# Waiting for the next PSUM bank ahead of a function's last product, and a new order of work, in a fused graph network

### What does this kernel compute?

```python
# x: (128 graphs, 128 nodes, 256 features); adj: (128, 128), shared by all graphs
x = _layernorm(x + _L0_gnn_ref(x, ...))   # A: masked attention, 8 heads, projection, then o + ln(o)
x = _layernorm(x + _L1_gnn_ref(x, ...))   # B: masked attention with biases, 8 heads
x = _layernorm(x + _L2_gnn_ref(x, ...))   # C: norm_adj @ (x @ weight) + bias
x = _layernorm(x + _L3_gnn_ref(x, ...))   # D: max over relu(pre) of products with adj

# attention, A and B alike
q, k, v = x @ Wq, x @ Wk, x @ Wv
attn = softmax(q @ k.T * scale + mask)
o = (attn @ v) @ Wo
```

### What was edited?

Three things change. First, `take_bank` no longer waits for the bank that it takes. The wait is a function of its own, `reserve_bank`, which each function calls right before its last product, for the bank that the next function will take.

```diff
                 n = len(ring_uses)
                 ring_uses[what, u, part] = n
+                return bank(what, u, part), bank_filled[n % RING_BANKS]
+
+            def reserve_bank():
+
+                n = len(ring_uses)
                 if n >= RING_BANKS:
                     pe.wait_ge(bank_emptied[n % RING_BANKS], n // RING_BANKS)
-                return bank(what, u, part), bank_filled[n % RING_BANKS]
...
                     for n, (w, x, c) in enumerate(terms):
                         if part == 0 and oc == 0 and n == 2 * FC:
                             pe.wait_ge(*emptied("xT", u))
+                        if oc == FC - 1 and n == len(terms) - 1:
+                            reserve_bank()
                         last = mm(to[:, oc * NB * P:(oc + 1) * NB * P], w[:, c, cols], x[:, c, :],
                                   start=(n == 0), stop=(n == len(terms) - 1))
```

```diff
                 if n == 0:
-                    pe.wait_ge(*emptied("q", u))
                     pe.wait_ge(*emptied("k", u))
...
                 to, done = take_bank("o", u, part)
-                pe.wait_ge(*emptied("v", u))
...
             def invert(u, b):
-                for g in range(GROUPS):
-                    dve.wait_ge(exp_done[g], NB * u + b + 1)
+                dve.wait_ge(exp_done[last_exps[u, b]], NB * u + b + 1)
```

Third, the lists of TensorE, ScalarE, VectorE and GpSimd have a new order, in the start, the step and the end. The calls are the same, but some stand in another step: `add_resid` and `statistics` of C one step later, `output` of B one step earlier. TensorE's step before and after:

```diff
             def step(u):
+                if is_unit(u - 5, "B"): pool_product(u - 5)
+                if is_unit(u, "A"): project(u, 0, "q")
                 if is_unit(u, "B"): project(u, 0, "q")
+                if is_unit(u, "B"): project(u, 1, "k")
                 if is_unit(u, "A"): project(u, 1, "k")
                 if is_unit(u, "B"): project_v(u)
-                if is_unit(u, "B"): project(u, 1, "k")
+                if is_unit(u, "B"): score_mask(u)
+                if is_unit(u - 1, "A"): probs_transpose(u - 1, 0)
+                if is_unit(u - 1, "A"): probs_transpose(u - 1, 1)
                 if is_unit(u, "A"): project_v(u)
                 if is_unit(u, "A"): score_mask(u)
-                if is_unit(u - 2, "B"): output(u - 2)
...
                 if is_unit(u - 1, "A"): values(u - 1)
+                if is_unit(u - 1, "B"): values(u - 1)
+                if is_unit(u + 1, "A"): transpose_input(u + 1)
                 if is_unit(u - 2, "B"): mix(u - 2)
-                if is_unit(u + 1, "A"): project(u + 1, 0, "q")
-                if is_unit(u - 5, "B"): pool_product(u - 5)
+                if is_unit(u + 1, "B"): transpose_input(u + 1)
                 if is_unit(u - 3, "B"): convolve(u - 3)
-                if is_unit(u - 1, "B"): values(u - 1)
+                if is_unit(u - 1, "B"): output(u - 1)
                 if is_unit(u - 1, "A"): output(u - 1)
```

More of the change, by code:

```diff
@@ L368, in project_v @@
                     for n, (x, w, c) in enumerate(terms):
+                        if b == NB - 1 and n == len(terms) - 1:
+                            reserve_bank()
                         last = mm(to[:, b * D:(b + 1) * D], x[:, c, b * P:(b + 1) * P],
@@ L418, in values @@
                             h, at = c * GROUPS + g, (c * NB + b) * P
+                            if b == graphs(u, part)[-1] and h == HEADS - 1:
+                                reserve_bank()
                             last = mm(to[g * HD:(g + 1) * HD, at:at + P], v[u % 2][:, b, h * HD:(h + 1) * HD],
@@ L430, in by_features @@
                             pe.wait_ge(*lo_ready)
+                        if b == graphs(u, part)[-1] and n == len(terms) - 1:
+                            reserve_bank()
                         last = mm(to[:, b * D:(b + 1) * D], x[:, c, b, :], w[:, c, :],
@@ L468, in mix @@
                         at = (c * NB + b) * P
+                        if c == FC - 1 and b == graphs(u, part)[-1]:
+                            reserve_bank()
                         last = mm(to[:, at:at + P], x_in("C", p)[:, b, c * P:(c + 1) * P], norm_adj_T[:],
@@ L492, in _ @@
             transpose_input(0)
+            score_mask(0)
             project(0, 0, "q")
             project(0, 1, "k")
-            score_mask(0)
-            score(0, 0)
+            project_v(0)
+            transpose_input(1)
             score(0, 1)
             score(0, 2)
-            transpose_input(1)
+            score(0, 0)
             score(0, 3)
             spread_columns()
+            project(1, 0, "q")
             transpose_graph()
-            project_v(0)
             project(1, 1, "k")
-            project(1, 0, "q")
             project_v(1)
             probs_transpose(0, 0)
-            transpose_input(2)
             score_mask(1)
+            probs_transpose(0, 1)
             score(1, 0)
-            probs_transpose(0, 1)
+            score(1, 2)
             score(1, 1)
-            score(1, 2)
             score(1, 3)
@@ L517, in _ @@
             values(0)
+            transpose_input(2)
+            fold_bias()
+            output(0)
             project(2, 0, "q")
-            output(0)
             project(2, 1, "k")
@@ L783, in _ @@
             save_k(0)
+            save_q(0)
             input_hi(1)
+            save_v(0)
             save_columns()
-            exps(0, 0, 3)
             exps(0, 0, 1)
-            save_v(0)
-            exps(0, 0, 0)
-            exps(0, 1, 0)
             exps(0, 0, 2)
             exps(0, 1, 1)
+            exps(0, 0, 0)
+            save_q(1)
+            exps(0, 0, 3)
+            exps(0, 1, 2)
+            exps(0, 1, 0)
+            exps(0, 1, 3)
             save_k(1)
-            exps(0, 1, 3)
-            exps(0, 1, 2)
             seed_scores(1, 3)
-            save_q(1)
+            save_probs(0, 0)
+            save_v(1)
+            save_probs(0, 1)
             split_weights(BLOCKS_A, BLOCKS_A + 1)
[L799 to L802, removed]
             save_probs(0, 2)
             save_probs(0, 3)
+            exps(1, 0, 2)
+            heads_hi(0)
+            seed_scores(0, 3)
+            split_weights(BLOCKS_A + 1, BLOCKS_A + 2)
+            exps(1, 0, 1)
+            input_hi(2)
             exps(1, 0, 0)
-            heads_hi(0)
-            exps(1, 0, 1)
             exps(1, 0, 3)
-            exps(1, 0, 2)
+            exps(1, 1, 2)
+            exps(1, 1, 0)
             exps(1, 1, 1)
-            exps(1, 1, 0)
-            exps(1, 1, 2)
+            exps(1, 1, 3)
+            seed_scores(2, 3)
             save_q(2)
-            split_weights(BLOCKS_A + 1, BLOCKS_A + 2)
-            exps(1, 1, 3)
-            seed_scores(0, 3)
             save_k(2)
-            seed_scores(2, 3)
+            split_weights(BLOCKS_A + 2, BLOCKS_A + 3)
+            split_weights(BLOCKS_B, BLOCKS_B + 1)
             save_probs(1, 0)
             save_v(2)
-            split_weights(BLOCKS_A + 2, BLOCKS_A + 3)
             save_probs(1, 1)
@@ L839, in step @@
                 if is_unit(u - 6, "B"): pool_rectify(u - 6)
                 if is_unit(u - 1, "A"): exps(u - 1, 1, 2)
+                if is_unit(u - 1, "A"): exps(u - 1, 1, 0)
+                if is_unit(u - 1, "B"): exps(u - 1, 1, 1)
+                if is_unit(u - 5, "B"): save_pooled(u - 5)
+                if is_unit(u - 1, "A"): exps(u - 1, 1, 1)
+                if is_unit(u - 1, "A"): exps(u - 1, 1, 3)
+                if is_unit(u - 1, "B"): exps(u - 1, 1, 2)
+                if is_unit(u, "A"): save_k(u)
@@ L857, in step @@
                 if is_unit(u - 1, "A"): save_probs(u - 1, 2)
                 if is_unit(u - 1, "A"): save_probs(u - 1, 3)
+                if is_unit(u, "B"): exps(u, 0, 2)
+                if is_unit(u - 1, "A"): heads_hi(u - 1)
+                if is_unit(u, "B"): exps(u, 0, 1)
+                if is_unit(u + 1, "A"): input_hi(u + 1)
+                if is_unit(u - 1, "B"): heads_hi(u - 1)
+                if is_unit(u - 2, "B"): mix_hi(u - 2)
+                if is_unit(u, "B"): exps(u, 0, 0)
@@ L1132, in _ @@
             input_lo(0)
+            make_masks()
             split_weights(0, 1)
             split_weights(1, 2)
-            make_masks()
+            split_weights(2, 3)
             scale_graph()
-            split_weights(2, 3)
-            row_max(0, 3)
+            split_weights(3, 4)
             row_max(0, 1)
+            row_max(0, 2)
             input_lo(1)
             row_max(0, 0)
+            row_max(0, 3)
             save_graph()
-            row_max(0, 2)
-            split_weights(3, 4)
             invert(0, 0)
             invert(0, 1)
-            input_lo(2)
-            row_max(1, 0)
-            row_max(1, 3)
-            row_max(1, 1)
-            row_max(1, 2)
-            heads_lo(0)
-            split_weights(BLOCKS_A, BLOCKS_A + 1)
+            row_max(1, 2)
+            row_max(1, 3)
+            row_max(1, 0)
+            split_weights(BLOCKS_A, BLOCKS_A + 1)
+            row_max(1, 1)
+            heads_lo(0)
+            save_folded()
+            input_lo(2)
+            split_weights(BLOCKS_A + 1, BLOCKS_A + 2)
             invert(1, 0)
@@ L1164, in _ @@
```

(43 more changed lines are left out.)

301 lines of the change are left out of this document (127 added, 174 removed).

### What does the profiler show before the change?

One profiled execution on the slowest core, in us unless ns is written; L12 is line 12 of the kernel. 1 busy time (PEld: TensorE's weight loads), 2 busy tenths in 40 slices (PEclk: granted clock), 3 DMA queues, 4 the chain that ended last, 5 costly groups with the idle time before them and its releaser, 6 DMA issues.

```text
span 242.4 us, 6593 instructions; the slowest of 8 cores (239.9 to 242.5 us)
## 1 busy us (share of the span) xinstructions
PE 217.5 (90%) x2354; PEld 188.1 (78%) x2354; DVE 197.5 (81%) x510; ACT 201.0 (83%) x743; POOL 149.6 (62%) x159
## 2 busy tenths in 40 slices
PE   7799999999999999999999999999999999893730
PEld 3778797989788989898979798889888878772510
DVE  0634679988858787979899989998999969899985
ACT  2449999999899989998999899989999999662520
POOL 1033346664666466756687749764877396978673
PEclk9999999999999999999999999999999999998555
DMA  5778000010100010000001000100001000010012
GB/s 144 185 126 214 16 3 26 22 46 1 37 9 3 0 47 6 0 3 0 3 3 46 3 0 3 38 8 4 1 3 43 3 1 3 1 43 0 26 63 88
DMA packets 7726, 7.70 MB, mean 32 GB/s; under 512 B 519, under 2 KB 7694, under 8 KB 7694
## 3 DMA queue, kind: packets, MB, share of 16 engines
q1 hardware_dynamic: 7694, 7.28, 11.4%
HBM read 5.18 MB, written 2.10 MB: 30 GB/s over the span
## 4 chain that ended last, share of the span: by engine, by line
PE 31%; ACT 23%; DVE 21%; POOL 13%; issue 9%; POOLq 0%; DVEq 0%; ACTq 0%
ACT probs L719 14%; PE ring L356 8%; POOL probs L1336 5%; PE ring L406 5%; PE ring L431 5%; PE scores L396 4%; ACT pT L733 3%; POOL rstd_I L1356 2%; PE ring L469 2%; PE ring L419 2%; DVE neg_max L996 2%; DVE stats_I L1028 2%; DVE pre_sum L1069 2%; PE scores L304 1%; PE ring L339 1%
## 5 line engine op out<-in xcount | busy, mean ns | idle before, releaser
L1336 POOL TENSOR_TENSOR probs<-probs,inv_denom 128x512 f32<-128x512 f32 x64 | 65.7, 1047 | 57.4 <-DVE inv_denom L1002 57.4
L719 ACT ACTIVATE probs<-scores,neg_max 128x128 f32<-128x128 f32 x256 | 93.1, 422 | 0.5 <-DVE neg_max L996 0.5
L719 ACT ACTIVATION_READ_ACCUMULATOR probs<-scores,neg_max 128x1 f32 x256 | 66.9, 261 | 0.0
L996 DVE TENSOR_REDUCE neg_max<-scores 128x4 f32<-128x512 f32 x64 | 40.9, 681 | 6.3 <-PE scores L396 6.3
L733 ACT COPY pT<-ring 128x512 f32<-128x512 f32 x64 | 37.3, 630 | 8.1 <-PE ring L406 7.8
L406 PE MATMUL ring<-ident,probs 128*128 128x128 f32 x256 | 36.1, 277 | 3.0 <-POOL probs L1336 2.4
L406 PEld LDWEIGHTS ring<-ident,probs 128*128 128x128 f32 x256 | 28.3, 140 | 8.7 <-issue 4.4
L396 PE MATMUL scores<-kT,qT 32*128 32x128 f32 x512 | 20.7, 286 | 0.9 <-ACT kT L704 0.6
L396 PEld LDWEIGHTS scores<-kT,qT 32*128 32x128 f32 x512 | 17.1, 186 | 5.4 <-issue 4.4
L419 PE MATMUL ring<-pT,v 128*32 128x128 f32 x512 | 18.7, 277 | 0.6 <-ACT pT L733 0.6
L1002 DVE RECIPROCAL inv_denom<-denom 128x8 f32<-128x8 f32 x32 | 6.3, 198 | 13.9 <-ACT probs L719 13.7
(11 more groups left out here) (139 smaller groups left out, 622.4 us busy)
## 6 DMA issues: line engine op xcount, KB each, us to landing
x_in_A<-in_x SPq DMA_DIRECT2D x8, 256.0 KB, 2.8
out<-result SPq DMA_DIRECT2D x7, 256.0 KB, 2.1
stage_A<-in_L_gnn_w_qkv SPq DMA_DIRECT2D x3, 256.0 KB, 5.5
stage_A<-in_L_gnn_w_proj SPq DMA_DIRECT2D x1, 256.0 KB, 6.8
stage_B<-in_L_gnn_Wq SPq DMA_DIRECT2D x1, 256.0 KB, 9.4
stage_B<-in_L_gnn_Wk SPq DMA_DIRECT2D x1, 256.0 KB, 11.8
stage_B<-in_L_gnn_Wv SPq DMA_DIRECT2D x1, 256.0 KB, 10.0
stage_B<-in_L_gnn_Wo SPq DMA_DIRECT2D x1, 256.0 KB, 11.0
```

What stands on the lines that cost most here:

```text
L719: last = nc.scalar.activation(probs[s][:, b, h, :], scores[g][:, slot * P:(slot + 1) * P], ACT.Exp, bias=neg_max[s][:, g, slot:slot + 1], ...
L996: nc.vector.tensor_reduce(neg_max[u % 2][:, g, :], scores[g][:].rearrange("p (n k) -> p n k", k=P), AX_X, ALU.max, negate=True).then_inc(m ...
L1336: tt(probs_, probs_, by, ALU.mult).then_inc(probs_ready[b * FC + c], 1)
```

### How fast was the old version?

| | |
|---|---|
| median of 3 runs | 244.35 us (243.31 to 244.37) |
| profiled execution | 244.33 us, span of the slowest core 242.4 us |
| spans of the eight cores | 239.9 to 242.5 us |
| TensorE products busy | 217.5 us (90%), 2354 instructions |
| TensorE weight loads busy | 188.1 us (78%) |
| VectorE busy | 197.5 us (81%) |
| ScalarE busy | 201.0 us (83%), 743 instructions |
| GpSimd busy | 149.6 us (62%) |
| chain that ended last | PE 31%, ACT 23%, DVE 21%, POOL 13%, issue 9% |

### What was predicted before the run?

TensorE and ScalarE were taken to bind together in the middle, 36 to 204 us. From 244.35 us, 2.5 (hoisted waits), 0.5 (reciprocal) and 0.4 (end) were subtracted: 241.0 us, range 236.5 to 246.0.

### What happened to the run time?

About level: a run takes 0.46% more time than it did.

The kernel became slower. It takes 245.62 us (median of 20 runs), beside 244.41 us for the kernel before; the ratio is 1.0046, with a 95% interval of 1.0032 to 1.0059.

What follows compares the result with a forecast made beforehand.

Steps and rivals of the forecast that it cites:

- Two engines bind in the middle: From 36 to 204 us TensorE is busy 163.30, ScalarE 160.03 of 168.00 us; at most about 4.7 us gain, plus hidden time.
- A function's start with a bank wait: TensorE in the middle: 0.12 us at a third of 140 bank uses, 5.6 us; 2.5 us gain after ScalarE's share.
- The hoisted wait may hold back a signal: Last product and its signal held, ScalarE idles: 0.04 us at 140 uses, 247 us; slower by over 0.5%: chance 0.23.
- One wait ahead of the reciprocal instead of four: VectorE in the middle: three waits removed, at most 9.6 us of queue time; 0.5 us gain on the path.
- Some 0.4 us of gain at the end: Last 38.40 us, a chain of normalisations with VectorE busy 33.48 us: the new order gains 0.4 us.
- The step that turned the direction: Middle, 36 to 204 us: nearly the same products, exponentials and copies after the change; no cost counted for the new order.

### Why was the prediction wrong?

Forecast were 241.0 us, a gain of 1.4%, from 236.5 to 246.0 us, with a chance of 0.62 for faster. Measured were 245.62 us beside 244.41 us, a loss of 0.46% (0.32% to 0.59%). The time lies in the range, near its upper end, but the direction was wrong.

**The main cause of the measured outcome** is the new order of work, above all in the three steps 9, 11 and 13, the first with work of layer D in them. With the new order alone, all waits as they were, the kernel took 247.02 us, 2.6 us more than before. Of the 3.0 us between the traces of these two kernels, 1.8 us lie in steps 9 to 13. In steps 9, 11 and 13 of the kernel after, VectorE has the second reciprocal of a unit behind the statistics of B and C, GpSimd has an inverse root between its two last scalings, and ScalarE has the copy `pool_hi`, which needs what VectorE has only just normalised, ahead of copies that are ready. ScalarE waits 0.64 us there in each of the three steps. In every kernel measured, the time of a pair of graphs was 24.2 to 24.4 us of ScalarE's work plus its idle time, so such waits lengthen it unless they cover others. With just these three calls moved, and the rest of the change in place, the kernel took 244.16 us, against 244.44 us for the kernel before on the same chip: the whole loss was gone.

Point by point:

- *Two engines bind in the middle, so 4.7 us at most by TensorE's busy time.* Both are nearly full. The gain was counted on TensorE first and then cut by a half for ScalarE. ScalarE's idle time in this stretch, 8.0 us before, didn't shrink but grew to 9.1 us. TensorE's busy time even rose by 2.5 us (by 1.5 us as the mean over the cores), with nearly the same products, so it is no measure of what can be saved. Part of its waiting is booked as busy: the same 32 products of `values` took 1.21 us at one place and 1.65 us at another, neither row showing idle time within.
- *A function's start with a bank wait costs TensorE 0.12 us, and hoisting the wait saves it at a third of 140 entries, 2.5 us after ScalarE's share.* **This step failed in its mechanism.** The longer start goes with what TensorE did before it. The first pair of products of a projection is followed after 0.34 us behind `values`, after 0.32 us behind `mix`, and after 0.23 or 0.24 us behind `pool_product`, `output` or another projection, also in the kernel before, where each has its bank wait at the start. Where the bank wait stands makes no difference: in the kernel after and with the waits hoisted in the old order the distance behind `values` is still 0.34 us, and with them put back in the new order it is still 0.23 us behind `pool_product`. All changes to the waits together are worth 1.4 us in the new order (247.02 us with the old waits, 245.62 us with the new), but no trace shows that this came from the hoisted ones.
- *The hoisted wait may hold back a signal, and gives 247 us then.* This was named as the way to the other side, and it is real, but not what made this change slow. In the old order, with the hoisted waits and the single wait of the reciprocal, the kernel took 248.11 us. One transpose of four was held for 1.25 us by a copy of q, and the time of a pair of graphs rose from 25.48 to 25.89 us as the mean over the cores. In the new order the waits help on balance. The two parts of the change are not additive: +2.6 and +3.7 us alone, +1.2 us together.
- *One wait ahead of the reciprocal instead of four, 0.5 us on the path.* The mechanism is there. Where nothing else stands in its way the reciprocal starts 0.12 us after the exponentials, and 0.22 to 0.29 us with four waits. In the three steps with layer D of the new order it starts after 1.18 us with the single wait and after 1.38 us with four, and ScalarE waits 0.64 instead of 0.86 us for layer D's input. So at least part of the 1.4 us is likely to come from here; the single wait was not run by itself. But the new order puts the statistics ahead of the reciprocal, and this costs more than the waits gave: it started after 0.84 us in the kernel before. Moved ahead of the statistics of B it starts after 0.12 us.
- *Some 0.4 us of gain at the end.* From the end of the last exponentials to the end the kernel before takes 34.08 us and the kernel after 33.99 us: 0.1 us.
- **The step that turned the direction** is the one that was not taken: the new order in the middle was given no cost at all ("nearly the same products, exponentials and copies are to be done"). The counts were right, and the order alone cost 2.6 us. The diff showed the places: `inverse_root("D")` between two `scale_probs`, `statistics("B")` ahead of `invert(u - 1, 1)`, `save_pool_hi` ahead of `save_probs`, and `add_resid` and `statistics` of C one step later, in the step that normalises with them.

One guess on the way fell as well. It looked as if TensorE's wait for the last scaled probabilities (0.38 us idle, groups 1.04 us apart instead of 0.44 us) were the loss. With the inverse root moved out of its way that wait was gone, and the kernel took 248.02 us: VectorE's normalisation took 1.53 instead of 0.73 us and ScalarE waited 1.45 us for it. With `pool_hi` alone moved behind two copies ScalarE's wait only changed places: 245.34 us. Both moved: 245.18 us. With the reciprocal moved too: 244.16 us. These waits covered each other, and most of the gain came only when all three were taken away.

What stays open: of the 1.38 us between the two traces, 0.86 us lie in steps 9 to 13. Another 0.63 us lie in front of the first unit's exponentials, where weight loads differ from run to run, and were not tested. The new order also loses 0.7 us in the steps ahead of unit 6's exponentials and gains 0.8 us in unit 1; neither was taken apart. The three moves were added one behind the other, so what the earlier reciprocal is worth without the two others isn't known. Nor were the hoisted waits, the omitted waits and the single wait of the reciprocal run apart in the new order.

### What carries over to other kernels?

When each engine runs a written list, take an engine that is nearly full and whose work for one period stays the same in every variant. Its idle time, wait by wait, shows what each variant loses; the engine with the most busy time, or the largest share of the chain, need not show it. Work plus idle time is the period for any engine, so the sum proves nothing: move the call that waits, and see whether the period follows. Read a new order in the step where the most work meets (here the first with layer D in it): a call that waits for something just produced, standing ahead of calls that are ready, can cost its whole wait. Before a longer distance between two instructions is put down to a wait, look at what stood ahead of it, and find the same wait elsewhere: in the trace of the kernel before, most projections had a bank wait at their start and no longer distance. A wait hoisted ahead of the last product can hold that product back; whether it does belongs to one order, and has to be judged again with each other order.

### What did the hardware show that was not expected?

Some of VectorE's scalar operations last until GpSimd's running operation on 512 columns has ended. In the kernel after, `var_eps_C`, 128 x 2 elements, took 1.22 us from 144.44 us, beside a GpSimd operation that ended at 144.34 + 1.29 = 145.63 us; the same form took 0.17 us as `var_eps_B` with GpSimd idle. The two halves of `x_in_D` took 0.73 us when they began 0.06 us before the end of a scaling, and 1.53 us beside 2.04 us of scaling, in the kernel with the inverse root behind both scalings, in all three steps alike. An inverse root on GpSimd did not lengthen them: the 0.73 us, from 147.95 us, ran beside `rstd_D`, which took 0.79 us from 148.12 us. Statistics beside the same scalings kept their time (`stats_D` at 146.81 us, 0.70 us). The Trainium skill, in "GPSIMD Engine Reference", section "Key points", says that GpSimd shares its SBUF interfaces with VectorE and contends with those of its instructions that run in a two-port mode or have two inputs in SBUF. By that rule, the trace agrees for the scalar operations, with 1.22 beside 0.17 us, if they run in such a mode, which no trace here shows. So an inverse root of 0.79 us between two scalings was not only in the way: VectorE could normalise beside it, and with the inverse root behind both scalings the kernel took 248.02 instead of 245.62 us.

The distance from the first to the second pair of a projection's products went by what TensorE had done just before, with medians of 0.34 us behind the 128*32 products of `values`, 0.32 us behind the 128x128 products of `mix`, and 0.23 or 0.24 us behind products of 256 or 512 columns. This held in all the traces, whether a bank wait stood between or not.
